# Which blocks of the expert table are formed early, and block 0 taken in ahead of the last projection

## The chip, the cores and the metric

The kernel runs on one core of a Trainium2 chip. The metric is the device time of one execution in microseconds; lower is better. The core has a matrix engine (TensorE, PE in the rows, which starts its weight loads as PEld), a vector engine (VectorE, DVE), an activation engine (ScalarE, ACT), a general engine (GpSimd, POOL) and SyncE (SP), which mostly issues DMAs. Each runs its own list of instructions in order and waits for the others by semaphores.

## What is computed

Three layers over 32 sequences of 256 frames of 64 values. The first joins five neighbouring frames, multiplies by a weight and normalises over all tokens; 252 tokens of 128 channels remain of each sequence, 8064 in all. The second is attention of 16 heads over a window of 13 tokens. The third is a mixture of eight experts, of which each token takes two.

```python
def _L0_ffn_ref(x, Wg, bg, W1, b1, W2, b2):
    xf = x.reshape(B * S, H)
    logits = xf @ Wg + bg
    probs = jax.nn.softmax(logits, axis=-1)
    _, top_idx = jax.lax.top_k(probs, TOP_K)
    mask = jnp.any(top_idx[:, :, None] == jnp.arange(NUM_EXPERTS)[None, None, :], axis=1)
    comb = probs * mask.astype(probs.dtype)
    out = jnp.zeros_like(xf)
    for e in range(NUM_EXPERTS):
        h = jax.nn.gelu(xf @ W1[e] + b1[e])
        y = h @ W2[e] + b2[e]
        out = out + comb[:, e:e + 1] * y
    return out.reshape(B, S, H)
h = _L0_tok_ref(x, L0_tok_W, L0_tok_b, L0_tok_gamma, L0_tok_beta)
h = h + _L0_attn_ref(_layernorm(h, axis=-1), L0_attn_qkv_w, L0_attn_qkv_b, L0_attn_rpb, L0_attn_proj_w, L0_attn_proj_b)
h = h + _L0_ffn_ref(_layernorm(h, axis=-1), L0_ffn_Wg, L0_ffn_bg, L0_ffn_W1, L0_ffn_b1, L0_ffn_W2, L0_ffn_b2)
```

## The kernel before

**Attention** runs over 16 chunks of 504 tokens (over_chunks, L379), in a software pipeline whose order is written out by hand in the four functions called attention (L700 GpSimd, L982 TensorE, L1268 ScalarE, L1747 VectorE). In iteration c, TensorE spreads the probabilities of chunk c over the channels in eight groups g (spread, L853), in each group an upper and a lower half (p_hi, p_lo; L858); other work stands between the groups (between, L983). VectorE multiplies each group by the values (weigh, L1551). TensorE waits for the groups in turn (s_pv), as it has two pairs of banks for them. Then follow the scores of chunk c + 1 (L841, L847), the gate logits of chunk c - 1 (L963) and the output projection of chunk c (project, L942 and L944), which ScalarE takes over (new_tokens, L1197). VectorE or GpSimd add up the products ahead of the projection (L422). For chunk 15 VectorE does both halves of that.

**The gate.** The gate picks two experts for each token: logits, a softmax, two picks (L1588 to L1648), then the rank of each token within its expert (ranks, L975 to L979), its slot (slot_step, L1656 to L1679) and two scattered stores of the token's row into that expert's region of slots in HBM (send, L672; eight scatters of each chunk on GpSimd). The chunks are gated in pairs up to chunk 11 and alone from chunk 12 on (GATED): group 6 is chunk 12, group 9 is chunk 15.

**The expert stage** works on 49 blocks of 384 rows (over_blocks, L384, iterations -3 to 51). A table gives each block its expert and first row. It is built in two parts by some twenty small VectorE steps, each waiting for the one before (step), and small matmuls: in the kernel before the first eight blocks come from the counts of the first 14 chunks (KNOWN), within iteration 15, and each carries a level, the number of chunks that must have been sent before it may be read (LEVELS, landed at L676). The rest of the table is made within the first blocks.

For a block SyncE reads the first row through a small DMA and a register (L546, L550) and loads the block (L558). TensorE transposes it (block_transposes, L1042). ScalarE and VectorE split it in two halves (xh at L1352, xl at L1852). Twelve matmuls form the inner products in banks 0 to 3 (inner, L1054 to L1056). GELU is ScalarE's (L1363), the halves of its result are VectorE's and ScalarE's (L1857, L1865, L1370). Then come 36 matmuls (outer, L1068 to L1072), their evacuation (L1839) and a scatter of the results on GpSimd (L730, three for a block). VectorE copies the result rows' ids (L1847); from block 4 on that waits until the scatter four blocks earlier has landed. GpSimd starts the scatters after the last send, the eight pads behind the regions and a wait for all of them. Finished chunks are fetched, weighted and added while later blocks run (FETCH_AT, SCALED_AT, ADDED_AT).

Of the kernel before, what the change touches and what calls it, by code (L numbers as in the profile page):

```python
# [70 lines left out]

Q_BANK = {n: 5 if n == 1 else 1 for n in range(NC)}
# [20 lines left out]
ROUND_UP = 2.0 ** 23  # L93

# [9 lines left out]
def tower(nc, x, tok_W, tok_b, tok_gamma, tok_beta, qkv_w, qkv_b, rpb, proj_w, proj_b,  # L104
          Wg, bg, W1, b1, W2, b2, out):
    ctx = ExitStack()
    with ctx:
# [112 lines left out]
        tb_vals = sb("tb_vals", [SEGS, 6])  # L220
        tb_counts = sb("tb_counts", [TT, len(LEVELS), KNOWN * NE], F16)
        tb_full = sb("tb_full", [SEGS, len(LEVELS)])
        tb_late = sb("tb_late", [1, len(LEVELS), EARLY])
        tb_need = sb("tb_need", [1, EARLY])
# [4 lines left out]
        tab_row = sb("tab_row", [1, NB, 2], I32)  # L229
        gelu_table = sb("gelu_table", [1, 1])  # L230
        first_row = [sb(f"first_row{i}", [1, 2], I32) for i in range(2)]
# [103 lines left out]
        s_tb_counts = sem("s_tb_counts")  # L335
# [109 lines left out]
        EARLY_NEW, EARLY_HAS, TABLE_EARLY = 8, 14, 22  # L445
        REST_NEW, REST_HAS, TABLE = 5, 10, 22 + 15
        RANKS = 320
        GS = 15
        SLS = 6
        ROUTES = 16 * TOP * TPC  # L450
# [11 lines left out]
        def _(sp):  # L462
# [74 lines left out]

            def load_block(b, u, inside):  # L540
                if inside(3):
                    n = b + 3
                    if n == EARLY:
                        sp.wait_ge(s_table, TABLE)
                    width = 2 if n < EARLY else 1
                    sp.dma_start(first_row[n % 2][:, 0:width], tab_row[0:1, n, 0:width]).then_inc(s_row[n % 2], 16)  # L546
                if inside(2):
# [47 lines left out]
        def _(pool):  # L595
# [104 lines left out]
            def attention(c, par, inside):  # L700
# [38 lines left out]
        def _(pe):  # L739
# [143 lines left out]
            def table_counts(groups):  # L883

                n = NE * groups
                pe.wait_ge(s_slot, SLS * groups)
                if groups == KNOWN:
                    pe.wait_ge(s_tb_counts, 1)
                else:
                    pe.wait_ge(s_table, TABLE_EARLY)  # L890
                    pe.wait_ge(s_tab_pad, 1)
                for col, upto in enumerate((1, 0)):
                    nc.tensor.matmul(bank[7][0:n, col:col + 1],
                                     counted[:, upto:upto + groups, :].rearrange("p i e -> p (i e)"), ones16[:, 0:1],
                                     start=True, stop=True)
                if groups == KNOWN:
                    for i in range(len(LEVELS)):
                        nc.tensor.matmul(bank[7][0:n, 4 + i:5 + i], tb_counts[:, i, :], ones16[:, 0:1], start=True, stop=True)
                nc.tensor.matmul(bank[7][0:n, 2:3], tb_expert[:, 0:n], ident[0:1, 0:1], start=True, stop=True
                                 ).then_inc(s_total, 1)  # L900

            def table_ends(groups, done):

                n = NE * groups
                pe.wait_ge(s_table, done)
                nc.tensor.matmul(bank[7][0:n, 3:4], tb_upto[0:n, 0:n], tb_new[0:n, :], start=True, stop=True
                                 ).then_inc(s_total, 1)

            def table_rows(groups, done):

                n = NE * groups
# [1036 lines left out]
```

## Time and profile before

| | |
|---|---|
| median of 3 runs | 738.99 us (737.82 to 741.63) |
| the profiled execution | 739.99 us |
| its span, first to last instruction | 737.7 us |
| mean granted TensorE clock | 0.937 |
| busy: PE, DVE, ACT, POOL | 625.7, 630.2, 423.8, 535.4 us |

Times in the rows are microseconds from the start of the span. The granted clock is 1.00 at 2.4 GHz and 0.50 at 1.2 GHz. A timeline merges neighbouring instructions of a kind; what stands in brackets is the idle time of the engine ahead of them and what ended it. Attention ends, and the expert stage begins, between 458 and 500 us.

### The profile page before, as it was taken

The numbers are of one execution on the slowest core, as the hardware profiler recorded it, in microseconds if no ns is written. First come the engines' busy times: TensorE is split into PE (matmuls) and PEld (weight loads), VectorE is DVE, ScalarE is ACT, GpSimd is POOL, SyncE is SP. The second block draws the span as 40 slices with busy tenths as digits, with TensorE's granted clock in tenths as the row PEclk, the third lists the DMA queues.
The fourth block names the chain that finished last, engine by engine and source line by source line (L and its number), as shares of the span: only waits on it lengthen the run. The fifth ranks groups of instructions, "written<-read, shape, count | busy, mean of one in ns | idle before, by whom it ended". The sixth has DMA issues, their size and how long they took to land.

```text
span 737.7 us, 16175 instructions
## 1 busy us (share of the span) xinstructions
PE 625.7 (85%) x5095; PEld 414.3 (56%) x5095; DVE 630.2 (85%) x1275; ACT 423.8 (57%) x1001; POOL 535.4 (73%) x487
## 2 busy tenths in 40 slices
PE   6876659998989889988899878849999999999980
PEld 3434225554556455554555445636788877777760
DVE  4755978999999899999999998847888999999985
ACT  3459733455534564445543443046777899998871
POOL 5546963663898878988889878666777777767673
PEclk9996978999999999999999988769999999999995
DMA  6534210000000110001100016225433565556624
GB/s 189 163 113 133 86 58 1 1 1 1 26 18 16 30 30 19 19 23 30 29 18 16 27 30 258 65 74 160 107 93 97 158 176 151 146 143 171 169 70 127
DMA packets 76656, 59.79 MB, mean 81 GB/s; under 512 B 8654, under 2 KB 70711, under 8 KB 76064
## 3 DMA queue, kind: packets, MB, share of 16 engines
q1 hardware_dynamic: 65216, 40.34, 19.7%
q0 software_dynamic: 11360, 18.43, 8.3%
q8 instruction: 44, 0.72, 0.4%
q14 instruction: 36, 0.29, 0.1%
HBM read 31.80 MB, written 28.30 MB: 81 GB/s over the span
## 4 chain that ended last, share of the span: by engine, by line
PE 45%; DVE 38%; ACT 6%; issue 5%; DMA 3%; POOL 1%; DVEq 0%; SPq 0%; POOLq 0%; ACTq 0%
DVE qk L1512 9%; PE banks L858 9%; DVE chan L1551 6%; PE banks L847 4%; PE banks L1054 3%; PE banks L1056 3%; PE banks L1055 3%; PE banks L1070 3%; PE banks L1068 3%; PE banks L1072 3%; DVE banks L1528 2%; DVE mx L1526 2%; PE banks L1042 2%; DVE p_lo L1542 2%; DVE sm L1533 2%
## 5 line engine op out<-in xcount | busy, mean ns | idle before, releaser
L422 POOL TENSOR_TENSOR chan<-chan 128x504 f32<-128x504 f32 (+1 forms) x87 | 139.2, 1622 | 53.7 <-DVE chan L1551 51.2
L1551 DVE TENSOR_TENSOR chan<-banks,v 128x819 f32<-128x819 f32 x128 | 125.5, 1005 | 16.9 <-PE banks L858 13.8
L672 POOL DMA_INDIRECT slots<-xrow,idx x96 | 96.0, 999 | 34.2 <-issue 33.6
L1363 ACT ACTIVATE chan<-banks,cols 128x384 f32<-128x384 f32 x196 | 103.9, 583 | 13.1 <-PE banks L1056 10.4
L1865 DVE SCALAR_TENSOR_TENSOR chan<-chan 128x384 f16<-128x384 f32 x196 | 104.5, 554 | 3.1 <-ACT chan L1370 0.9
L1068 PE MATMUL banks<-qk,chan 128*128 x588 | 101.2, 219 | 0.8 <-DVE chan L1865 0.8
L1072 PE MATMUL banks<-qk,chan 128*128 x588 | 101.2, 219 | 0.0
L1070 PE MATMUL banks<-qk,chan 128*128 x588 | 101.1, 219 | 0.0
L858 PE MATMUL banks<-p_hi,head_expand 128*128 128x504 f16 (+1 forms) x256 | 68.2, 360 | 37.6 <-ACT p_hi L1181 22.6
L1512 DVE TENSOR_TENSOR qk<-banks,k 128x2772 f32<-128x2772 f32 (+1 forms) x32 | 93.9, 2936 | 3.7 <-ACT q_copy L1242 3.7
L730 POOL DMA_INDIRECT results<-bias,ids x72 | 77.9, 1082 | 25.3 <-issue 21.9
L942 PE MATMUL banks<-proj_sb,chan 128*126 128x128 f32 x640 | 84.5, 280 | 1.8 <-DVE chan L422 1.8
L858 PE MATMUL banks<-p_lo,head_expand 128*128 128x504 f16 (+1 forms) x256 | 72.1, 372 | 9.5 <-DVE p_lo L1542 9.5
L942 PEld LDWEIGHTS banks<-proj_sb,chan 128*126 128x126 f32 x640 | 77.5, 193 | 2.4 <-DVE chan L422 1.9
L1054 PE MATMUL banks<-q_copy,qk 128*128 128x384 f16 x196 | 64.8, 331 | 4.1 <-issue 3.7
L1055 PE MATMUL banks<-xnT,qk 128*128 128x384 f16 x196 | 64.7, 330 | 0.0
L1056 PE MATMUL banks<-q_copy,qk 128*128 128x384 f16 x196 | 64.7, 330 | 0.0
L1185 ACT ACTIVATE banks<-banks 128x819 f32<-128x819 f32 x16 | 13.4, 837 | 86.0 <-DVE banks L1528 86.0
L858 PEld LDWEIGHTS banks<-p_hi,head_expand 128*128 128x128 f16 x256 | 18.5, 103 | 77.8 <-DVE chan L1551 38.8
L1068 PEld LDWEIGHTS banks<-qk,chan 128*128 128x128 f16 x588 | 57.5, 98 | 4.1 <-issue 0.9
L1070 PEld LDWEIGHTS banks<-qk,chan 128*128 128x128 f16 x588 | 57.5, 98 | 3.1
L1072 PEld LDWEIGHTS banks<-qk,chan 128*128 128x128 f16 x588 | 57.5, 98 | 0.0
(247 smaller groups left out, 1490.4 us busy)
## 6 DMA issues: line engine op xcount, KB each, us to landing
pool_mem<-slots SPq DMA_DIRECT2D x49, 198.0 KB
qk<-results SPq DMA_DIRECT2D x32, 252.0 KB
pool_mem<-in_L_ffn_W_dram SPq DMA_DIRECT2D x16, 256.0 KB, 3.2
w_halves<-pool_mem SPq DMA_DIRECT2D x32, 128.0 KB, 2.1
out_dram<-tokens SPq DMA_DIRECT2D x16, 252.0 KB
qk<-in_x_dram SPq DMA_DIRECT2D x15, 256.0 KB, 4.2
qk<-w_halves SPq DMA_DIRECT2D x1, 3072.0 KB, 12.8
slots<-pad POOLq DMA_DIRECT2D x8, 198.0 KB, 3.5
```

The lines of the kernel that those rows point to most:

```text
L422: return eng.tensor_tensor(into, into, more, ALU.add)
L672: pool.indirect_dma_start(out=slots, out_offset=bass.IndirectOffsetOnAxis(ap=idx[i % 4][:, j, at + t:at + t + 1], axis=0), in_=xrow[j][buf ...
L858: ins = nc.tensor.matmul(dst, head_expand[:, ROWS[g], :], part[:, j0:j0 + nj, :], start=first, stop=not first)
L942: nc.tensor.matmul(dst, pv[:, CT * j + TT * t:CT * j + TT * t + TT], proj_sb[:, :], start=(j == SUMS[0]), stop=False)
L1054: nc.tensor.matmul(dst, hi, xh[par][:, :], start=True, stop=False)
L1068: nc.tensor.matmul(dst, act_hi[par][:, a:a + 128], hi, start=(i == 0), stop=False)
L1070: nc.tensor.matmul(dst, act_hi[par][:, a:a + 128], lo, start=False, stop=False)
L1072: ins = nc.tensor.matmul(dst, act_lo[par][:, a:a + 128], hi, start=False, stop=(i == FC - 1))
L1363: nc.scalar.activation(act32[u % 2][:, BLK * i:BLK * i + BLK], bank[i][:, 0:BLK], ACT.Gelu_apprx_tanh, bias=b1_c[:, bass.ds(e * FC + i, 1) ...
L1512: V.tensor_tensor(view(qk[par], C, L * b, [CT, KS - JP[c]], [1, L]), view(banks, C, 512 * Q_BANK[c] + L * b, [0, KS - JP[c]], [1, L]), vie ...
L1551: V.tensor_tensor(view(pv, C, SUB * g, [CT, KS], [1, SUB]), by_key(4 + 2 * (g % 2)), view(v[par], C, LP * b + SUB * t, [1, KS], [1, SUB]), ...
L1865: V.scalar_tensor_tensor(act_lo[par][:, BLK * i:BLK * i + BLK], act32[par][:, BLK * i:BLK * i + BLK], HSCALE, act_hi[par][:, BLK * i:BLK * ...
```

## The change

The first eight blocks are now those that twelve chunks fill completely (rounded down where it was rounded up), so one semaphore value for "the first twelve chunks are in slots" takes the place of the levels. Their table is made an iteration earlier, in iteration 14. Block 0 is loaded, transposed (into bank 2, behind g = 4 of chunk 15), split and multiplied by W1 within iteration 15, ahead of the last projection; block 1 is transposed ahead of the ranks of chunk 15. The gates of the last two chunks use other banks, since banks 0 to 3 then hold block 0's inner products. The rest of the table takes off what the early blocks have taken (tb_taken, tb_gone).

```diff
-KNOWN = GATE_OF[NC - 3] + 1
-LEVELS = (NC - 5, NC - 4, NC - 3)
-NEEDED = [(TOP * CT * (GATED[GATE_OF[c]][-1] + 1) + NE * (BLK - 1)) // BLK for c in range(NC)]
+GT_BANK = [5 if g == NC - 1 else 0 for g in range(NC)]
+LG_BANK = [5 if g >= NC - 2 else 0 for g in range(NC)]
+RANK_BANK = [{NC - 2: 7, NC - 1: 6}.get(cs[0], 3) for cs in GATED]
+KNOWN = GATE_OF[ALONE - 1] + 1
+SENT_KNOWN, SENT_ALL = 1, 2
+NEEDED = [max((TOP * CT * (GATED[GATE_OF[c]][-1] + 1) + NE * (BLK - 1)) // BLK, EARLY + NE) for c in range(NC)]
...
             sp.wait_ge(s_table, TABLE_EARLY)
+            sp.wait_ge(s_level, SENT_KNOWN)
...
-                    if n < EARLY:
-                        level = nc.sync.value_load(first_row[n % 2][0:1, 1:2], min_val=1, max_val=len(LEVELS) + 1)
-                        wait_alone(sp, s_level, level)
-                    elif n == EARLY:
-                        sp.wait_ge(s_level, len(LEVELS) + 1)
+                    if n == EARLY:
+                        sp.wait_ge(s_level, SENT_ALL)
...
                 if inside(-2) and c - 2 >= ALONE:
                     send(c - 2)
-                    if c - 3 in LEVELS:
+                    if c - 3 == ALONE - 1:
                         landed(c - 3)
...
+            def early_counts():
+                n = NE * KNOWN
+                pe.wait_ge(s_slot, SLS * KNOWN)
+                pe.wait_ge(s_v, NC)
...
+            def early_ends():
+                n = NE * KNOWN
+                pe.wait_ge(s_table, EARLY_NEW)
+                nc.tensor.matmul(bank[1][0:n, EARLY_AT + 3:EARLY_AT + 4], tb_upto[0:n, 0:n], tb_new[0:n, :],
+                                 start=True, stop=True).then_inc(s_total, 1)
...
+            def block_transposes(b, buf):
+                pe.wait_ge(s_xb[buf], 4 * (b - buf) + 16)
+                wait(pe, s_xl, b)
+                if b == 0:
+                    pe.wait_ge(s_sc, SMS * NC)
+                for t in range(SPT):
+                    ins = nc.tensor.transpose(bank[X_BANK(b)][:, 128 * t:128 * t + 128], xb[buf][:, t, 0:C], ident[:, :])
+                ins.then_inc(s_xbT, 1)
...
+                    if g == 2 and c - 2 == NC - 1:
+                        block_transposes(1, 1)
                     if g in (2, 3) and c - 2 in ENDS_WITH:
                         ranks(ENDS_WITH[c - 2], g == 2)
...
+                    if g == 4 and c == NC - 1:
+                        block_transposes(0, 0)
...
                 if inside(1):
                     scores(c + 1)
+                if c == NC - 2:
+                    early_counts()
                 if inside(-1):
                     gate_logits(c - 1)
+                if c == NC - 2:
+                    early_ends()
+                if c == NC - 1:
+                    pe.wait_ge(s_whalves, 32)
+                    pe.wait_ge(s_table, TABLE_EARLY)
+                    held["inner"] = expert_of(0)
+                    inner(0, 0, held["inner"])
                 if inside(0):
                     project(c)
+                if c == NC - 2:
+                    early_rows()
...
+                    if j == 1 and g == NC - 1:
+                        rows_transposed(g)
...
+                if c == NC - 1:
+                    upper_input(0)
-                if inside(-1):
+                if inside(-1) and c - 1 < NC - 1:
                     rows_transposed(c - 1)
...
+            V.tensor_reduce(tb_each[:, :], view(ident, KNOWN * NE, 0, [1, NE], [NE, KNOWN]), AX.X, ALU.add
+                            ).then_inc(s_same, 1)
+            dve.wait_ge(s_same, 1)
+            V.tensor_copy(tb_same[:, :].rearrange("p (i e) -> p i e", e=NE), view(tb_each, KNOWN * NE, 0, [0, NGR], [1, NE])
+                          ).then_inc(s_same, 1)
...
+                    if c == NC - 1 and g == 6:
+                        lower_input(0, 0)
...
                 if inside(1):
                     softmax_less_max(c + 1)
+                if c == NC - 2:
+                    early_new()
...
                 if inside(1):
                     softmax_scale(c + 1)
-                if c == NC - 1:
-                    table_new(KNOWN, 1)
-                    assert n[0] == EARLY_NEW
-                    table_has(KNOWN, 2)
+                if c == NC - 2:
+                    early_has()
                     assert n[0] == EARLY_HAS
...
                 if inside(0) and c < NC - 1:
                     residual_shift(c)
+                if c == NC - 2:
+                    early_taken()
+                    early_blocks()
+                    assert n[0] == TABLE_EARLY
```

early_new has five steps, early_has five, early_taken two and early_blocks four. In the kernel before, the same parts of the table stood in iterations 15 and 16, with 8, 6 and 8 steps.

## Rows read from the trace of the kernel before

**Rows 1.** The page: the chain of work that ended last, shares by engine
```profile
PE 45%; DVE 38%; ACT 6%; issue 5%; DMA 3%; POOL 1%; DVEq 0%; SPq 0%; POOLq 0%; ACTq 0%
```
**Rows 2.** Busy time by stretch: PE, PEld, DVE, ACT, POOL, then clock, DMA share, GB/s
```profile
480.00:490.00 10.00, 3.54 (x22) 2.85 (x18) 4.89 (x32) 5.66 (x16) 4.69 (x6) 0.68 0.16 37
```
**Rows 3.** Timeline of VectorE, iterations 14 and 15: start, length, what, idle before
```profile
448.57 1.02 DVE L1528 TENSOR_TENSOR banks<-banks,mx 128x819 f32<-128x819 f32 x1
...
454.30 0.88 DVE L1565 BATCH_NORM_STATS2 gst<-tokens 126x6 f32<-126x128 f32 x4 [1.16 <-ACT tokens L1197]
...
458.48 1.93 DVE L1551 TENSOR_TENSOR chan<-banks,v 128x819 f32<-128x819 f32 x2
...
467.13 1.00 DVE L1551 TENSOR_TENSOR chan<-banks,v 128x819 f32<-128x819 f32 x1
...
474.80 0.14 DVE L1692 TENSOR_SCALAR tb_m<-banks 64x2 f32<-64x2 f32 x1
...
476.33 0.15 DVE L1701 TENSOR_TENSOR tb_new<-tb_m 64x1 f32<-64x1 f32 x1
```
**Rows 4.** Timeline of TensorE, iterations 14 and 15
```profile
448.10 1.34 PE L942 MATMUL banks<-proj_sb,chan 128*126 128x128 f32 x10
...
459.55 0.87 PE L858 MATMUL banks<-p_hi,head_expand 128*128 128x504 f16 x2 [0.89 <-DVE chan L1551]
...
463.74 0.53 PE L858 MATMUL banks<-p_hi,head_expand 128*128 128x504 f16 x2
...
467.75 1.04 PE L963 MATMUL banks<-wg_sb,gxT 128*126 128x8 f32 x8 [0.67 <-ACT gxT L1225]
...
471.04 2.50 PE L942 MATMUL banks<-proj_sb,chan 128*126 128x128 f32 x10 [1.80 <-DVE chan L422]
...
479.36 0.38 PE L944 MATMUL banks<-tokens,add_rows 127*126 127x128 f32 x2
```
**Rows 5.** Timeline of ScalarE, behind the projection of chunk 14
```profile
453.67 0.60 ACT L1197 ACTIVATE tokens<-banks 126x512 f32<-126x512 f32 x1 [1.58 <-PE banks L944]
```
**Rows 6.** Timeline of GpSimd: last scatter of chunk 12, first of 14, first of results
```profile
465.57 0.98 POOL L672 DMA_INDIRECT slots<-xrow,idx  x1 [0.30 <-issue]
...
484.11 0.98 POOL L672 DMA_INDIRECT slots<-xrow,idx  x1 [4.09 <-issue]
...
513.61 1.03 POOL L730 DMA_INDIRECT results<-k,ids  x1 [4.58 <-DMA slots<-pad]
```
**Rows 7.** Timeline of SyncE: the row numbers of blocks 0, 1; block 0's load
```profile
484.72 1.32 SPq L546 DMA_DIRECT2D first_row<-tab_row  x2
488.12 0.43 SPq L558 DMA_DIRECT2D pool_mem<-slots  x1
```
**Rows 8.** The register load of a row number: ns min, median, max
```profile
L550 SPq TENSOR_LOAD <-first_row x49: 449/730/1142, 486.5 to 692.4; - x49
```
**Rows 9.** Stretches of a quarter microsecond: length, clock, DMA share, GB/s
```profile
490.75:491.00 0.25, 0.50 0.78 224
```
**Rows 10.** Timeline of TensorE: block 0's transposes and inner products, inner(1), outer(0)
```profile
493.08 0.88 PE L1042 MATMUL banks<-ident,pool_mem 128*128 128x128 f32 x3
...
496.28 0.50 PE L1054 MATMUL banks<-q_copy,qk 128*128 128x384 f16 x1
...
501.04 0.33 PE L1054 MATMUL banks<-q_copy,qk 128*128 128x384 f16 x1
...
502.99 0.22 PE L1068 MATMUL banks<-qk,chan 128*128 x1
```
**Rows 11.** Timeline of VectorE: lower half of block 0's input; block 4's ids
```profile
494.58 0.56 DVE L1852 SCALAR_TENSOR_TENSOR xnT<-banks,q_copy 128x384 f16<-128x384 f32 x1 [0.87 <-ACT q_copy L1352]
...
519.17 0.20 DVE L1847 COPY ids<-pool_mem 128x3 int32<-128x3 int32 x1 [0.75 <-DMA results<-k,ids]
```
**Rows 12.** Stretches: busy PE, clock, DMA share, GB/s, first part of the last projection
```profile
471.00:476.50 5.50, 5.46 (x24) 0.50 0.17 48
```
**Rows 13.** Timeline of VectorE in the prologue
```profile
23.41 0.68 DVE L1410 SCALAR_TENSOR_TENSOR qk<-banks,qk 128x512 f16<-128x512 f32 x1
```

More of the change, by code:

```diff
@@ L980, in ranks, with inner @@
                                      ).then_inc(s_rank, 1)
+            def block_transposes(b, buf):
[6 more added lines that the diff above has]
+                ins.then_inc(s_xbT, 1)
+            def inner(b, par, e):
+                pe.wait_ge(s_xl, b + 1)
+                for i in range(FC):
+                    if b == 0 and i == FC - 1:
+                        pe.wait_ge(s_slot, SLS * (NGR - 3) + 1)
+                    wait(pe, s_gelu, FC * (b - 1) + i + 1)
+                    of_expert = (slice(None), bass.ds(e, 1), slice(C * i, C * i + C))
+                    hi, lo = (w[of_expert].rearrange("p a c -> p (a c)") for w in (w1_hi, w1_lo))
+                    dst = bank[i][:, 0:BLK]
+                    nc.tensor.matmul(dst, hi, xh[par][:, :], start=True, stop=False)
+                    nc.tensor.matmul(dst, hi, xl[par][:, :], start=False, stop=False)
+                    nc.tensor.matmul(dst, lo, xh[par][:, :], start=False, stop=True
+                                     ).then_inc(s_h, 1)
@@ new lines, in outer @@
+            def outer(b, par, e):
+                pe.wait_ge(s_split, FC * b + FC)
+                wait(pe, s_ev, b - 1)
+                for t in range(SPT):
+                    for i in range(FC):
+                        of_expert = (slice(None), bass.ds(e, 1), slice(C * i, C * i + C))
+                        hi, lo = (w[of_expert].rearrange("p a c -> p (a c)") for w in (w2_hi, w2_lo))
+                        a = BLK * i + 128 * t
+                        dst = bank[5 + par][:, 128 * t:128 * t + 128]
+                        nc.tensor.matmul(dst, act_hi[par][:, a:a + 128], hi,
+                                         start=(i == 0), stop=False)
+                        nc.tensor.matmul(dst, act_hi[par][:, a:a + 128], lo,
+                                         start=False, stop=False)
+                        ins = nc.tensor.matmul(dst, act_lo[par][:, a:a + 128], hi,
+                                               start=False, stop=(i == FC - 1))
+                ins.then_inc(s_y, 1)
@@ L1348, in experts @@
             def experts(b, u, inside):
-                if inside(1):
-                    act.wait_ge(s_xbT, b + 2)
-                    wait(act, s_h, FC * b)
-                    nc.scalar.activation(xh[(u + 1) % 2][:, :], bank[4][:, 0:BLK], ACT.Copy, scale=XSCALE
-                                         ).then_inc(s_xh, 1)
+                if inside(1) and b >= 0:
+                    upper_input(b + 1)
                 if inside(0):
@@ new lines, in early_blocks @@
+            def early_blocks():
+                dve.wait_ge(s_total, 3)
+                experts_of, first_of = (bank[1][0:1, EARLY_ROWS + EARLY * j:EARLY_ROWS + EARLY * j + EARLY] for j in range(2))
+                e, u = tb_e[0:1, 0:EARLY], tb_u[0:1, 0:EARLY]
+                step(V.tensor_scalar(tab_e[:, 0:EARLY], experts_of, float(NE), float(NE - 1), ALU.add, ALU.min))
+                step(V.tensor_scalar(e, experts_of, float(NE), float(REGION), ALU.add, ALU.mult))
+                step(V.tensor_tensor(u, first_of, tb_id[0:1, 0:EARLY], ALU.add))
+                step(V.scalar_tensor_tensor(tab_row[:, 0:EARLY], u, float(BLK), e, ALU.mult, ALU.add))
@@ L1891, in experts @@
                     lower(b, u % 2, 0)
-                if inside(1):
+                if inside(1) and b >= 0:
                     lower_input(b + 1, (u + 1) % 2)
```

274 lines of the change are left out of this document (126 added, 148 removed).

## The prediction

> **What bounds the kernel now.** I read the views from coarse to fine. The chain of work that ended last is shared by TensorE and VectorE, 45% and 38% [rows 1]: two engines hand work back and forth, and a delay on either moves the end. The busy time by stretch then shows where the diff could gain. Between attention and the expert stage TensorE is busy for 3.54 of 10 us, at a mean granted clock of 0.68 [rows 2]. So the change aims at a real hole, of some 10 us. What matters is how it fills the hole, and what it puts ahead of it, so I went on in order of time through chunks 14 and 15 on each engine, then through the queues that block 0's input passes.
>
> In chunk 15 VectorE weighs the eight groups of tokens from 458.48 to 468.13 us, fed by TensorE, which has finished the fifth group (g = 4) at 463.8, where the sixth starts [rows 3, 4]. The last projection starts at 471.04, waiting for VectorE's sums, and ends at 479.74 [rows 4]. From there a chain through ScalarE, the gate of chunk 15 and GpSimd's sends leads to the first scatter of results at 513.61 [rows 6]. At 519.17 VectorE's copy of block 4's ids waits for the landing of that scatter [rows 11]. So the expert stage's early blocks are paced by GpSimd, not only by TensorE. All sums below are shifts of these times.
>
> **Part 1: the table ahead of the projection of chunk 14.** The new early_ends stands on TensorE between the logits of chunk 13 and project(14), and waits for early_new on VectorE, which stands behind softmax_less_max(15). That reduction's second step runs from 448.57 to 449.6 [rows 3]. Table steps wait for each other; eight of them start between 474.80 and 476.33, 0.22 each [rows 3]. Five steps: 449.5 + 1.1 = 450.6. A short pass of two matmuls takes 0.38 (that at 479.36 [rows 4]): 451.0. Project(14) started at 448.10 [rows 4], so it is held for 2.9 us. Nothing covers this: behind it on ScalarE stand new_tokens(14) at 453.67 and then the copy of p_hi(15) [rows 5], and on VectorE the statistics of chunk 14 already wait 1.16 us for new_tokens, with p_lo(15) and the rest of the gate behind them [rows 3]. early_new and early_has (ten steps, 2.2 us) lie inside this hold. The last six steps (early_taken, early_blocks, 1.3 us) come just ahead of weigh(15), which starts with no wait in the trace: they are added in full. Weigh(15) starts 4.2 us later, at 462.7; g = 4 is done on TensorE at 468.0.
>
> **Part 2: block 0 in the middle of chunk 15.** block_transposes(0) stands behind g = 4 and needs block 0 in SBUF. Its load needs s_level, raised by landed(11), which stands on GpSimd behind send(12). That send ends at 465.57 + 0.98 = 466.55 [rows 6]. Nothing in part 1 touches it: ahead of it stand send(11) and GpSimd's sums for chunk 14, which the diff leaves alone. SyncE then reads the row number: from its first issue to the load of block 0 passed 3.4 us (484.72 to 488.12 [rows 7]), in which one more register was loaded than now, 0.73 us by the median of the same kind [rows 8]. So 2.7 us, with 0.3 for the semaphores: load at 469.6. The load issued at 488.12 had DMA traffic until about 491.0 [rows 9], 3.0 us: block 0 lands at 472.6. TensorE, in order, stands still from 468.0 to 472.6, and with it VectorE's last three groups. **This stall of 4.6 us swallows the 4.2 of part 1**, as its end is set by GpSimd alone. What is left in front of the landing can vary: 0.1 to 1.0 for the semaphore (1.0 is the length of a send), 2.4 to 3.4 for the row, 2.6 to 3.4 for the data, so 471.6 to 474.4.
>
> From the end of g = 4 to the end of weighing took 468.13 - 463.8 = 4.3 us at full clock. Now come on top three transposes, 0.9 at half clock, and lower_input(0) on VectorE ahead of the last group, 0.5 [rows 10, 11]: 472.6 + 0.9 + 4.3 + 0.5 = 478.3. After such a stall the clock is at its lower level (1.2 GHz): two matmuls took 0.87 us at 459.55, against 0.53 at full clock at 463.74 [rows 4]; a group has two such pairs, so up to 2.0 more for three groups. I take half, 479.4, a shift of 11.3 us (10.2 to 12.2).
>
> **Part 3: inner(0) ahead of project(15).** Before: from 468.13 to the projection's end 11.6 us, of which 2.9 waited for sums and then half the clock: 471 to 476.5 ran at 0.50 [rows 12]. After: the logits 1.0 (1.04 at full clock, at 467.75), a register load 0.4, inner(0) 2.0 (501.04 to 503.0 for the same twelve matmuls), the projection 5.5 (448.10 to 453.67, where ScalarE takes it over): 8.9 if the clock is up [rows 4, 5, 10]. With logits and inner(0) at half clock it is 3.0 more, 11.9. The twelve dense matmuls are the part that helps: they fill the wait for the sums and warm the array for the projection. I take 10.2, between the two but nearer to the warm one, since some six dense microseconds of TensorE lie ahead of it; against that, the old logits at 467.75 and the idle 1.80 us behind them were followed by the lower clock. Projection's end: 479.4 + 10.2 = 489.6, **9.9 us late**. Ends: 478.3 + 8.9 = 487.2 (7.5 late), 480.3 + 11.9 = 492.2 (12.5), and 15 with half of the projection at the lower clock too.
>
> The Trainium skill (TensorE: Matmul & The Clock Gate, Part 1: The HAM clock gate) says that the throttled clock is the default and that only lasting activity releases it. By that rule the logits' sparse columns after the stall would leave inner(0) at half clock, and the projection would end at 491 rather than 489.6; by the rows, where the clock was full in the old logits at 467.75 and half in the projection behind them [rows 4, 12], it is open which it meets; both lie within the forecast's own range.
>
> **Part 4: behind the projection.** The gate of chunk 15 moves to bank 5 and its transposed copy ahead of the second set of rows: 0.4 to 0.9 us less on that side chain, not on GpSimd's. The sends of chunks 14 and 15, the pads and the wait for all of them hang on the projection's end exactly as before: send(14) started 4.4 us behind it, at 484.11 [rows 6]. Hence the first scatter of results moves by 9.9 us. The expert blocks start with inner(0) done: from 496.28 to inner(1) at 501.04 4.8 us fall away [rows 10], but inner(1) now runs in the cold place, 1.9 us longer, so the lead is 2.9 us. At block 4 VectorE waits for scatter 0, as it already did for 0.75 us [rows 11]; there **the lead is turned into a wait**. From block 4 on everything is 9.9 us late. The number of blocks stays 49 and their order costs nothing; fetches of chunks 0 and 1 move three blocks on, between work that has room for them: 0.
>
> **Part 5: the prologue.** Two small VectorE steps (tb_each, tb_same) stand ahead of the fifth lower_frames, which started at 23.41 without a wait [rows 13]: 2 x 0.22 = 0.4 us, added.
>
> **Sum**, against the profiled execution's own time of 739.99 us (span 737.7 and 2.3 around it): 739.99 + 9.9 + 0.4 = 750.3. The median of the runs is 738.99, 1.0 less; so I forecast 749.3.
>
> **Rivals.** (a) *GpSimd doesn't pace the early blocks.* The lead of 2.9 us is kept: 746.4. For it: TensorE has the larger share of the chain [rows 1]. Against: the visible wait at 519.17. (b) *The load comes in time.* If level, row and data took under some 1.5 us in all, TensorE wouldn't stall; then only part 1's 4.2 and 1.2 of new work in the weighing stay: 473.5 + 8.9 to 11.9, the projection ends 2.7 to 5.7 late, 743.4 in the middle. Against: the three prices above are all from rows. (c) *The other side, faster.* Neither the load nor the table holds TensorE: the table's steps fit in the idle of VectorE (1.16 ahead of its statistics) and weighing ends at 469.9; the warm chain of 8.9 then ends at 478.8, 0.9 early, and with the lead of 2.9 and the prologue's 0.4 the time is 735.6, at best near 734. Its place is the hole ahead of project(15), its price the half clock of the old projection (3 us); it decides from the point at which block 0 lands before g = 4 ends, 464 to 468. Against: landed(11) can't be earlier than 466.55. (d) *It does little*: the moved gate and warm clock give back what the stalls take, 739 to 742; this would need both stalls under half their price.
>
> **How the numbers follow.** Forecast 0.60, (a) 0.19, (b) 0.08, (c) 0.06, (d) 0.07. A change of 0.5% (3.7 us) is about what a measurement of this kernel can tell. Above 742.7: forecast, (a), and most of (b), 0.84; below 735.3: 0.05, the faster part of (c); within: 0.11. The range runs from the lower part of (a) and (b), 743.4, to 15 late with a small rest for the tail, 754; the late end of the landing (474.4) lies inside it. It leaves out (c), (d), half of (b), and the extreme of the clock.
>
> **What would show it.** Right: three transposes of block 0 with several microseconds of idle before them, whose releaser is the load; landing near 472.6; project(14) starting about 2.9 us late; the gap between the fifth and sixth weighing of chunk 15 near 5 us; first scatter near 523.5; a wait of some 3 to 4 us at block 4's ids on VectorE. Wrong: transposes without idle (then b or c), no longer wait at block 4 (then a), a projection of chunk 15 of over 8 us (then the upper end). The forecast falls if the semaphore for the first twelve chunks rises earlier than GpSimd's send(12) allows, which only the trace of after can show.

## The result, and the profile after

The changed kernel took 756.15 us in the median of 4 runs (754.31 to 758.64), beside 738.81 us (737.82 to 741.63, 4 runs) before: a ratio of 1.0230, 95% interval 1.0197 to 1.0263. It is 17.3 us slower. The forecast was 749.3, with a range up to 754.0. The profiled execution took 754.31 us, 14.3 more than that of before; the rest of this section explains those 14.3.

The page of after: the span, and the chain of work that ended last by engine.
```profile
span 752.2 us, 16139 instructions
...
PE 44%; DVE 37%; ACT 6%; issue 6%; DMA 3%; POOL 2%; POOLq 1%; DVEq 0%; SPq 0%; ACTq 0%
```
The chain has hardly changed since [rows 1]. Shares don't tell where 14 us went, so the reading goes by positions: the same instruction of both traces, and how much later it starts in after (its shift). In chunk 14, ahead of the edit, GpSimd's sums start within 0.1 us of each other, so the positions can be subtracted.

**Chunks 14 and 15.** Timeline of TensorE of after: the table's matmul and the projection of chunk 14, block 0's transposes, the logits, the first inner product, the last projection.
```profile
450.37 0.32 PE L903 MATMUL banks<-tb_new,tb_upto 48*48 48x1 f32 x2 [1.70 <-DVE tb_new L1750]
450.62 2.50 PE L962 MATMUL banks<-proj_sb,chan 128*126 128x128 f32 x10
...
470.50 0.55 PE L1013 MATMUL banks<-ident,pool_mem 128*128 128x128 f32 x3 [0.21 <-DMA pool_mem<-slots]
...
475.62 1.02 PE L984 MATMUL banks<-wg_sb,gxT 128*126 128x8 f32 x8 [1.66 <-DVE chan L1603]
476.74 0.33 PE L1025 MATMUL banks<-q_copy,qk 128*128 128x384 f16 x1
...
480.20 1.43 PE L962 MATMUL banks<-proj_sb,chan 128*126 128x128 f32 x10
```
Timelines of ScalarE, then VectorE, of after: tokens of chunk 14, the statistics that wait for them, weigh(15), tokens of chunk 15.
```profile
459.11 0.60 ACT L1236 ACTIVATE tokens<-banks 126x512 f32<-126x512 f32 x1 [6.63 <-PE banks L964]
...
485.86 0.60 ACT L1236 ACTIVATE tokens<-banks 126x512 f32<-126x512 f32 x1 [4.57 <-PE banks L964]
```
```profile
459.81 0.87 DVE L1617 BATCH_NORM_STATS2 gst<-tokens 126x6 f32<-126x128 f32 x4 [5.26 <-ACT tokens L1236]
...
464.93 0.15 DVE L1776 SCALAR_TENSOR_TENSOR tab_row<-tb_u,tb_e 1x8 int32<-1x8 f32 x1
465.12 3.04 DVE L1603 TENSOR_TENSOR chan<-banks,v 128x819 f32<-128x819 f32 x3
...
474.48 1.00 DVE L1603 TENSOR_TENSOR chan<-banks,v 128x819 f32<-128x819 f32 x1
```
Project(14) starts 2.5 us late (450.62 against 448.10 [rows 4]). But it ends, where ScalarE takes it over, 5.4 us late (459.11 against 453.67 [rows 5]). The clock of after by stretch, over project(14), its first part, inner(0) and project(15), says why (columns as in [rows 2]):
```profile
450.60:459.10 8.50, 8.50 (x54) 8.37 (x52) 3.63 (x12) 0.74 (x3) 6.37 (x8) 0.64 1.00 410
450.60:456.00 5.40, 5.40 (x27) 5.39 (x26) 3.63 (x12) 0.74 (x3) 4.18 (x5) 0.50 1.00 409
476.70:480.20 3.50, 3.46 (x12) 1.84 (x13) 3.43 (x6) 0.00 (x0) 2.89 (x3) 0.56 0.18 49
480.20:485.90 5.70, 5.70 (x54) 5.70 (x53) 3.22 (x17) 0.27 (x2) 4.35 (x5) 0.97 0.18 49
```
Behind the wait the projection ran 5.4 us at 0.50, the 1.2 GHz level: 8.5 us instead of 5.5. With the last six table steps (463.95 to 465.08) weigh(15) starts 6.6 us late (465.12 against 458.48 [rows 3]). Block 0 then hardly holds TensorE, 0.21 us, and the last projection ends 6.1 us late (485.86 against 479.8, the first tokens behind it).

Timeline of SyncE of after: the row numbers of blocks 0 and 1, block 0's load. Below it GpSimd's last scatter of chunk 12, first of 14, and first of results.
```profile
465.11 1.29 SPq L553 DMA_DIRECT2D first_row<-tab_row  x2
467.80 0.43 SPq L562 DMA_DIRECT2D pool_mem<-slots  x1
```
```profile
465.44 0.98 POOL L676 DMA_INDIRECT slots<-xrow,idx  x1 [0.30 <-issue]
...
490.18 0.98 POOL L676 DMA_INDIRECT slots<-xrow,idx  x1 [3.12 <-issue]
...
520.70 1.03 POOL L734 DMA_INDIRECT results<-k,ids  x1 [5.43 <-DMA slots<-pad]
```
SyncE starts 0.03 us after the table is done (465.08), though the last scatter of chunk 12 only begins at 465.44. The semaphore of the level was up already. The row takes 2.7 us to the load, the data 2.6 more to the release.

**The expert stage.** VectorE of after, copies of the ids of blocks 3 and 4, and TensorE around block 4:
```profile
515.86 0.16 DVE L1924 COPY ids<-pool_mem 128x3 int32<-128x3 int32 x1
525.60 0.17 DVE L1924 COPY ids<-pool_mem 128x3 int32<-128x3 int32 x1 [6.13 <-DMA results<-k,ids]
```
```profile
527.25 0.87 PE L1013 MATMUL banks<-ident,pool_mem 128*128 128x128 f32 x3 [4.75 <-DVE xnT L1819]
```
```profile
525.00:531.00 6.00, 3.59 (x12) 1.84 (x13) 4.42 (x12) 1.49 (x3) 4.75 (x5) 0.50 0.27 79
```
Block 3 is 1.1 us late (514.81 before), though the last projection was 6.1 late: the work on block 0 that was done ahead has won a lead of 5 us. Block 4 is 6.4 late (519.17 [rows 11]), so the lead has become a wait, of 6.13. TensorE idles 4.75 us in it and comes back at half clock, at which it forms block 4's inner products; by block 8 the shift is 8.1 us (543.78 against 535.65). There it stays up to block 24 (612.46 against 604.49).

Then comes a second loss. VectorE of after at blocks 24 and 25, ScalarE's weighing of finished chunks there, and SyncE's fetches of chunks 0 to 3:
```profile
612.46 0.16 DVE L1924 COPY ids<-pool_mem 128x3 int32<-128x3 int32 x1
612.53 0.68 DVE L1947 TENSOR_TENSOR tokens<-tokens,qk 126x512 f32<-126x512 f32 x1
617.60 0.69 DVE L1947 TENSOR_TENSOR tokens<-tokens,qk 126x512 f32<-126x512 f32 x1 [4.39 <-ACT qk L1427]
621.69 0.16 DVE L1924 COPY ids<-pool_mem 128x3 int32<-128x3 int32 x1
```
```profile
606.61 1.28 ACT L1427 ACTIVATE qk<-qk,weight 126x128 f32<-126x128 f32 x4
...
610.90 2.44 ACT L1427 ACTIVATE qk<-qk,weight 126x128 f32<-126x128 f32 x8
...
616.28 2.46 ACT L1427 ACTIVATE qk<-qk,weight 126x128 f32<-126x128 f32 x8
```
```profile
596.26 0.88 SPq L571 DMA_DIRECT2D qk<-results  x2
...
600.58 0.89 SPq L571 DMA_DIRECT2D qk<-results  x2
...
604.86 1.90 SPq L571 DMA_DIRECT2D qk<-results  x2
...
609.40 0.83 SPq L571 DMA_DIRECT2D qk<-results  x2
```
Block 25 is 12.2 us late (609.47 before), block 31 is 15.0 late, the last block 15.1. Four fetches stand in four successive iterations, where before two stood at 575.33 and 579.65 and two at 597.38 and 601.42. So ScalarE weighs two chunks in one iteration, twice, and VectorE waits 4.39 us for it. The account of the profiled execution is thus 6.1 (to the last projection's end), 2.0 more up to block 8, and 7.0 at blocks 25 to 31, 15.1 at the last block, of which 0.8 comes back behind it.

### The profile page after: what moved, and what is told of

Read it like the earlier page. It is cut to its first block, busy times and chain, and to the rows that moved or that the text cites. A ratio compares the mean times of both kernels' runs of the same rounds, so it can differ in the third digit from the quotient of the medians.

```text
span 752.2 us, 16139 instructions
## 1 busy us (share of the span) xinstructions
PE 629.7 (84%) x5086; PEld 416.1 (55%) x5086; DVE 629.1 (84%) x1272; ACT 425.0 (57%) x1001; POOL 538.1 (72%) x487
## 4 chain that ended last, share of the span: by engine, by line
PE 44%; DVE 37%; ACT 6%; issue 6%; DMA 3%; POOL 2%; POOLq 1%; DVEq 0%; SPq 0%; ACTq 0%
DVE qk L1564 9%; PE banks L862 8%; DVE chan L1603 6%; PE banks L851 4%; PE banks L1025 4%; PE banks L1027 3%; PE banks L1026 3%; PE banks L1041 3%; PE banks L1043 3%; PE banks L1039 3%; DVE banks L1580 2%; DVE mx L1578 2%; DVE p_lo L1594 2%; DVE sm L1585 2%; PE banks L1013 2%
## 5 line engine op out<-in xcount | busy, mean ns | idle before, releaser
L1025 PE MATMUL banks<-q_copy,qk 128*128 128x384 f16 x196 | 66.8, 341 | 5.0 <-issue 4.6
L1026 PE MATMUL banks<-xnT,qk 128*128 128x384 f16 x196 | 66.5, 339 | 0.0
L1027 PE MATMUL banks<-q_copy,qk 128*128 128x384 f16 x196 | 66.4, 339 | 0.0
## 6 DMA issues: line engine op xcount, KB each, us to landing
qk<-w_halves SPq DMA_DIRECT2D x1, 3072.0 KB, 12.3
```

What stands on the lines that cost most here:

```text
L1025: nc.tensor.matmul(dst, hi, xh[par][:, :], start=True, stop=False)
```

## The experiments

Ratios are to the kernel before, measured beside each group on one chip. The time origins of the profiles differ: GpSimd's sums for chunk 14 start at 440.22 before, at 440.13 after, and between 437.95 and 444.07 in the runs below, whatever the edit. So I compare intervals within a profile, or take this start off.

**First group: the two losses apart.** The clamp of NEEDED is the one line that moves the fetches, and it works in the kernel before as well.
```diff
-NEEDED = [(TOP * CT * (GATED[GATE_OF[c]][-1] + 1) + NE * (BLK - 1)) // BLK for c in range(NC)]
+NEEDED = [max((TOP * CT * (GATED[GATE_OF[c]][-1] + 1) + NE * (BLK - 1)) // BLK, EARLY + NE) for c in range(NC)]
```


> The kernel before with one line of the change alone: NEEDED is at least 16, so chunks 0 and 1 are fetched at iterations 22 and 23 instead of 19 and 20, next to chunks 2 and 3 at 24 and 25. Theory (the pile-up of four fetches costs the second part of the loss, seen in the trace of after as a shift that goes from 8.0 to 15 us between blocks 22 and 32): 6 to 8 us slower than before, about 745.5, nothing moved ahead of block 20. Rival (the second part comes from the early blocks' order or from GpSimd's later start, and not from the fetches): within 1 us of before, 739.

Measured: 746.67 us (745.45 to 747.99), ratio 1.0084 (1.0062 to 1.0105). That is 6.1 us above the 740.57 of before in this group. The shift of the ids stays near 2.2 (1.9 to 2.4, the difference of origins) up to block 24 and is 9.3 at block 31. The same wait of 4.39 us stands at the same place. One line of the diff, without any of the rest, costs 6 to 7 us. VectorE of this run:
```profile
611.78 0.69 DVE L1875 TENSOR_TENSOR tokens<-tokens,qk 126x512 f32<-126x512 f32 x1 [4.39 <-ACT qk L1380]
```

The opposite, in the changed kernel: the two fetches two blocks earlier.
```diff
-FETCH_AT = [n + 6 + c % 2 for c, n in enumerate(NEEDED)]
+FETCH_AT = [n + 6 + c % 2 - 2 * (c < 2) for c, n in enumerate(NEEDED)]
```


> After with the fetches of chunks 0 and 1 two iterations earlier (20 and 21), so that no two chunks are weighted and added in one iteration; nothing else. Theory: the second part of the loss (about 7 us) is gone, the first (8.0 us from block 6 on) stays: 747 to 750. Rival: 755, as after.

Measured: 747.61 us (744.48 to 749.45), ratio 1.0082 (1.0055 to 1.0109). VectorE of this run adds with no wait, and the shift is 12.3 at block 24 and 12.0 at block 31 (its origin is some 4 us later):
```profile
612.55 0.69 DVE L1947 TENSOR_TENSOR tokens<-tokens,qk 126x512 f32<-126x512 f32 x1
...
616.85 0.69 DVE L1947 TENSOR_TENSOR tokens<-tokens,qk 126x512 f32<-126x512 f32 x1
```
The second loss hangs on the position of the fetches alone.

The first loss: early_ends not ahead of project(14) but within it, behind its first quarter (the loop over b), as the kernel before had it for its own table.
```diff
                 for b in range(CB):
+                    if c == NC - 2 and b == 1:
+                        early_ends()
...
-                if c == NC - 2:
-                    early_ends()
```


> After with the early_ends matmul moved between the two halves of the projection of chunk 14; nothing else. Theory: the projection of chunk 14 starts at 448 instead of 450.6 and runs at full clock, weighing of chunk 15 starts at about 459.8 instead of 465.1, the first scatter of results at about 715 less 200, that is 515.3 instead of 520.7, and the time falls by 5 us, to about 750. If the level semaphore rises only when the last scatter of chunk 12 has ended (466.4), SyncE's first read of a row number stays at 466.5 or later and TensorE waits for block 0, and less than 3 us are won; if it rises when GpSimd's sequencer has handed its work on, the read starts with the table, near 459.8. Rival (the hold is covered by something later): 755.

Measured: 752.13 us (750.00 to 755.64), ratio 1.0160 (1.0121 to 1.0199). The projection of chunk 14 now runs through at full clock, and the matmul of the table waits for nothing:
```profile
449.77 1.34 PE L964 MATMUL banks<-proj_sb,chan 128*126 128x128 f32 x10
...
452.58 0.25 PE L903 MATMUL banks<-tb_new,tb_upto 48*48 48x1 f32 x2
```
```profile
449.00:455.70 6.70, 6.67 (x58) 6.34 (x58) 6.13 (x20) 1.58 (x4) 5.18 (x6) 1.00 0.90 319
```
So the wait of 1.70 us and the half clock behind it belong together. The wait for block 0 is now visible, at 1.16 us: less delay ahead brings TensorE to the load sooner. That takes part of the gain back: GpSimd's first scatter of results starts at 518.55, not at the 515.3 that was expected (1.1 us of this is the later origin).

Both edits together:

> Both edits of the two runs before: spaced fetches and early_ends inside the projection of chunk 14. If the two losses are separate and add up: 755 - 7 - 5 = 743. If GpSimd's first scatter of results still paces block 4, the shift from block 6 on is 2 to 3 us against before, 741 to 743; if the lead of the expert stage could be kept, below 738.

Measured: 744.60 us (743.07 to 747.14), ratio 1.0067 (1.0043 to 1.0091), a little above the expected 741 to 743. TensorE of this run at block 0, and the stretch of the groups behind it:
```profile
467.23 0.90 PE L1015 MATMUL banks<-ident,pool_mem 128*128 128x128 f32 x3 [1.73 <-DMA pool_mem<-slots]
```
```profile
467.00:475.00 8.00, 6.88 (x27) 4.18 (x27) 4.99 (x11) 1.07 (x2) 0.23 (x1) 0.63 0.31 76
```
Project(14) now takes 5.9 us (447.73 to 453.67), 0.4 more than before. Weigh(15) starts 6.05 us behind its end, where before it was 4.81: the 1.2 us of the last table steps. But the weighing itself takes 14.1 us (459.72 to 473.79), 4.4 more than before. TensorE's stall for block 0, 1.73 us, is back, and the lower clock around it lasts longer: it was at 0.50 from 460 us on, ahead of the stall, as it was in the early groups before, and it stays there until 472.9. In the run without this stall, below, it is back at 1.00 by 466. This is the mechanism of part 2 of the prediction, but in small and in another kernel.

SyncE's first row number is here at 461.07. The table is done at 459.69, 1.4 us sooner, so here the read waited for the semaphore of the level. Yet the last scatter of chunk 12, behind which the increment stands, ends only at 465.64: the semaphore doesn't wait for the end that the trace shows.

**Second group: who turns the lead into a wait.** In the combined version, GpSimd's wait for pads and last sends stands behind the results of blocks 0 and 1 instead of ahead of them; block 8 and later still wait for it.
```diff
             pad_regions(nc.gpsimd, range(NE))
-            pool.wait_ge(s_pads, 16 * NE)
-            pool.wait_ge(s_pad_last, 16)
-            landed(NC - 1)
...
+                if b == 3:
+                    pool.wait_ge(s_pads, 16 * NE)
+                    pool.wait_ge(s_pad_last, 16)
+                    landed(NC - 1)
```


> e4_both with one more edit: GpSimd issues the eight pads as before but waits for them, and for the last sends, only behind the results of blocks 0 and 1. Blocks 0 to 7 are full in this kernel and need neither. Theory (block 4's ids wait for the landing of scatter 0, and that is what pins the expert stage to GpSimd): the first scatter of results 4 to 5 us earlier, the wait of 3.85 us at block 4 gone, and the time 3.5 to 4.5 us below e4_both, that is 740 to 741. Rival (TensorE and VectorE pace the stage, the wait is made up for later): no difference from e4_both, 744.6.

Measured: 738.43 us (736.18 to 746.49), ratio 1.0002 (0.9971 to 1.0034), 0.65% below the run with both edits. GpSimd's first scatter of results, and VectorE at block 4:
```profile
513.19 1.03 POOL L731 DMA_INDIRECT results<-k,ids  x1 [0.30 <-issue]
```
```profile
518.83 0.17 DVE L1925 COPY ids<-pool_mem 128x3 int32<-128x3 int32 x1 [0.31 <-DMA results<-k,ids]
```
The same edit on the changed kernel alone:

> The changed kernel with the late wait for the pads alone; hold of the projection of chunk 14 and crowded fetches stay. Theory: the wait of 6.1 us at block 4 falls to about 1, the shift of blocks 6 to 22 from 8.0 to about 3 us, and the time is 5 us below the changed kernel, about 750 to 751. Rival (the 8 us come from the hold itself, whichever engine carries it): no difference.

Measured: 747.85 us (743.50 to 749.97), ratio 1.0133 (1.0097 to 1.0168). The wait at block 4 is 0.17 us instead of 6.13:
```profile
516.86 0.23 DVE L1925 COPY ids<-pool_mem 128x3 int32<-128x3 int32 x1 [0.17 <-DMA results<-k,ids]
```
Both confirm it: the wait at block 4 is GpSimd's queue, and it is what cost the lead. Counted from GpSimd's sums for chunk 14, block 8 of this run is 0.3 us late, beside 8.2 in the changed kernel. Not all of that is the edit's work: ahead of it, project(14) took 7.0 us here (448.44 to 455.46) and not 8.5, though it stood behind the same wait, of 1.81 us. How long the lower clock lasts behind such a wait differs between runs of the same code.

Then block 0's transposes two groups later, where the load has come, on top of the combined version with the late wait for the pads:
```diff
-                    if g == 4 and c == NC - 1:
+                    if g == 6 and c == NC - 1:
                         block_transposes(0, 0)
...
-                    if c == NC - 1 and g == 6:
+                    if c == NC - 1 and g == 7:
                         lower_input(0, 0)
```


> e5 with block 0's transposes behind the seventh group (g = 6) instead of the fifth, and its lower half split behind the eighth. Block 0 landed at 467.2 in e4_both, where TensorE stood still for 1.73 us before the transposes. Theory (the stall on the load costs what is left of the first loss): no wait for the load, the last weighing ends 2 to 3 us earlier and the time is 2 to 3 us below e5. Rival (the split of block 0 is now late and holds the inner products and the projection): no gain over e5, or up to 1 us lost.

Measured: 732.63 us (731.79 to 735.64), ratio 0.9924 (0.9901 to 0.9946): faster than both kernels, and 5.8 us below the combined version with the late wait alone (738.43), where 2 to 3 were expected. TensorE of this run no longer waits at block 0, and the last projection runs at full clock:
```profile
466.25 0.49 PE L1016 MATMUL banks<-ident,pool_mem 128*128 128x128 f32 x3
```
```profile
472.00:477.60 5.60, 5.56 (x50) 5.36 (x48) 4.86 (x17) 0.24 (x2) 4.38 (x5) 1.00 0.19 54
```
And, from the version of the first group with both edits, the order of the inner product and the projection turned back:
```diff
+                if inside(0):
+                    project(c)
                 if c == NC - 1:
...
                     inner(0, 0, held["inner"])
-                if inside(0):
-                    project(c)
```


> e4_both with block 0's inner products behind the projection of chunk 15 instead of ahead of it. Theory (the inner products fill the wait for the sums and keep the clock up for the projection): the projection starts about 1 us later than the logits' end plus the wait for the sums, partly at half clock, and ends within 1 us of where it ends in e4_both, so the time is within 1 us, 744 to 746. Rival (the clock would be up anyway): the projection ends 1 to 2 us earlier and so does the kernel, 743.

Measured: 743.97 us (741.87 to 747.67), ratio 1.0083 (1.0049 to 1.0118), beside 1.0067 (1.0043 to 1.0091) with inner(0) ahead. The projection of this run starts behind a wait and half of it runs at the lower clock:
```profile
474.28 1.49 PE L964 MATMUL banks<-proj_sb,chan 128*126 128x128 f32 x10 [1.55 <-DVE chan L426]
...
475.99 2.34 PE L964 MATMUL banks<-proj_sb,chan 128*126 128x128 f32 x10
```
It takes 7.2 us from its start to ScalarE's tokens, against 5.5 with inner(0) ahead. So inner(0) does keep the clock up for the projection, but it also takes 2 us ahead of it. Counted from GpSimd's sums for chunk 14, the projection ends 0.4 us later than with inner(0) ahead, and in time the two orders can't be told apart.

**Third group: what the gain is made of.** Is it the late wait for the pads alone (first, on the kernel before), or the earlier projection alone (second, the combined version with the wait for the pads back in its old place)? The combined version ran again beside them.

> The kernel before with one edit: GpSimd waits for the pads and for the last sends behind the results of blocks 0 and 1, not ahead of them. Question: does the gain of the combined version come from this edit alone? In the kernel before, the first scatter of results waited 4.58 us for the pads, but VectorE's copy of block 4's ids waited only 0.75 us. Theory (the early blocks are then paced by TensorE and VectorE, and the wait of 0.75 is all that the edit can take away): 738 to 738.5, a ratio of 0.999, no difference that can be measured. Rival (GpSimd's scatters pace more than that one wait shows): the gain would be that of the combined version, 732 to 734.

Measured: 738.20 us (735.60 to 740.33), ratio 0.9994 (0.9973 to 1.0014). No difference: the theory holds.

> The combined version (table end inside the projection of chunk 14, fetches spaced, block 0's transposes two groups later) without the late wait for the pads. Theory: the early lead of some 6 us is then lost again at block 4, which waits for the first scatter behind the pads, and the scatter itself comes as early as the last projection does: with the projection's end 4.9 us ahead of that of the version with the transposes behind the fifth group, the first scatter is some 5 us earlier than there (511.5) and the time 739.5 to 740. Rival (the lead survives): 733.

Measured: 741.05 us (737.28 to 741.96), ratio 1.0024 (1.0006 to 1.0042). The lead is lost again at block 4, as expected, and a little more than expected: GpSimd's first scatter starts at 514.80, not 511.5 (its origin is 1.2 us later than that of the version from which 511.5 was worked out).
```profile
519.70 0.17 DVE L1924 COPY ids<-pool_mem 128x3 int32<-128x3 int32 x1 [6.15 <-DMA results<-k,ids]
```


> The combined version once more, on the same chip as the two others: 732 to 733 us, a ratio of 0.990 to 0.994, if the gain is that of the kernel and not of a chip.

Measured: 735.75 us (733.04 to 737.75), ratio 0.9958 (0.9938 to 0.9979). The gain is there again, and its size is uncertain between 0.2% and 1.0% over the two measurements. Each half alone gives nothing; together they gain. Block 4 starts 5.0 us before that of the run with late pads alone (514.23 against 519.25); 1.7 of this is the difference of origins, so 3.3 are won.

**Last: the second loss, taken apart.** ScalarE weighs chunk 2's first part in the same iteration as chunk 1's first, as its fourth weighing. VectorE's addition waits for a count, TOP * c + j + 1, which is 5 for it. (For chunk 1's second part, the fifth weighing, the count is 4 and so too low; the wait for 5 ahead of it on VectorE covers that.)
```diff
+SCALED_ORDER = sorted(SCALED_AT, key=lambda cj: (SCALED_AT[cj], cj))
+SCALED_BY = {cj: i + 1 for i, cj in enumerate(SCALED_ORDER)}
...
-                dve.wait_ge(s_first, TOP * c + j + 1)
+                dve.wait_ge(s_first, SCALED_BY.get((c, j), TOP * c + j + 1))
```


> The changed kernel with one edit: VectorE's additions of finished chunks wait for as many weighings as ScalarE has really put in order up to theirs. After the change ScalarE weighs chunk 2's first part behind chunk 1's first, in the same iteration, as its 4th weighing, while VectorE's addition of it waits for a count of 5, so for a weighing of the next iteration, behind the next block's GELUs. Theory (that wait, 4.39 us in the profile, is the step of 4.2 us at block 25; the rest of the loss there is ScalarE's crowding by eight weighings in two iterations instead of four): the step at block 25 falls to under 1 us, the slower growth up to block 31 (some 2.8 us) stays, the time is 751.5 to 752.5 against 756. Rival 1 (the whole second loss hangs on it): 748, as with spaced fetches. Rival 2 (the crowding alone does it, and the wait only shows it): no difference, 755 to 756.

Measured: 749.64 us (748.35 to 751.63), ratio 1.0128 (1.0101 to 1.0155), 2 us below what the theory said. VectorE of this run, the same two additions:
```profile
612.65 0.69 DVE L1949 TENSOR_TENSOR tokens<-tokens,qk 126x512 f32<-126x512 f32 x1
613.49 0.69 DVE L1949 TENSOR_TENSOR tokens<-tokens,qk 126x512 f32<-126x512 f32 x1 [0.15 <-ACT qk L1429]
```
The shift goes from 8.1 at block 24 to 8.5 at block 25 (12.2 in the changed kernel), then to 11.1 at block 31 (15.0). So 3.7 to 3.9 of the 7 us are a wait for the wrong weighing, one iteration on and behind the next block's GELUs. The other 3 us stay. ScalarE is busy without a gap over these blocks (25.00 of the 25 us from 601 on; before, 23.29 of the 25 us that begin 8 us earlier), so I read them as crowding on ScalarE. That is argued and not shown: only the spaced fetches, which take both away, bear on it. The median lies between the theory's and rival 1's 748; the positions in the profile speak for the theory.
```profile
sum 25.00, PE 23.73 PEld 18.92 DVE 23.98 ACT 25.00 POOL 17.05; mean PE 4.75 PEld 3.78 DVE 4.80 ACT 5.00 POOL 3.41
```

## Why the prediction was wrong

The direction was right; the size was outside the range. The step that failed is in part 4: **"fetches of chunks 0 and 1 move three blocks on, between work that has room for them: 0"**. They moved into the iterations just ahead of those of chunks 2 and 3, and cost 7.0 us in the profile (6.1 by the clamp alone on the kernel before). I looked at the fetches as DMAs. What they carry along, the weighings on ScalarE and the additions on VectorE with their counted semaphore, I neither placed nor costed. The constants of before and after could have been written out by hand: SCALED_AT was 18 to 21 and then 23 to 26, and became 21 to 26 with two weighings each at 23 and 24.

The other steps, in order:

- **Part 1, project(14) held for 2.9 us**: 2.5, right. But the term "weigh(15) starts 4.2 us later" was too small: 6.6. The projection behind the wait ran partly at half clock, 8.5 us instead of 5.5. I charged the lower clock to the projection of chunk 15, and not to this one, though both are the same matmuls behind a wait of nearly 2 us (1.70 and 1.80). So project(14) ended 5.4 us late, and the last six table steps came on top with 1.2 (predicted 1.3).
- **Part 2, the stall of 4.6 us for block 0**: 0.21. Of the chain of prices, the row (2.7) was right and the data nearly (2.6 against 3.0); the start was wrong. I put the semaphore at 466.55 + 0.3, the end of GpSimd's last scatter of chunk 12. SyncE read at 465.11, and in the version with the earlier table at 461.07. The landing was 470.4, not 472.6, and g = 4 ended later than predicted. The stated condition for the fall of this step ("if the semaphore for the first twelve chunks rises earlier than GpSimd's send(12) allows") came true. The end of weighing came 7.4 us late (475.48), not 11.3.
- **Part 3, from the end of weighing to the end of the projection 10.2 us**: 10.35, right, though divided otherwise: inner(0) at a clock of 0.56, the projection at 0.97. The projection's end came 6.1 us late instead of 9.9, by the error of part 2. For inner(0) I had weighed a half clock against a full one. The trace has both: the logits ahead of it took 1.02 us, as at full clock, and the clock was at 1.00 up to 477.1, within the third of its twelve matmuls. Then it fell to 0.50, and it was back at 1.00 by 480.6, with TensorE busy without a gap from 476.7. The Trainium skill (TensorE: Matmul & The Clock Gate, Part 1: The HAM clock gate) says that the throttled clock is the default and that activity releases it. The trace agrees in that the clock rose again behind these busy 3.8 us. But it had not stayed down since a stall, as I had read from that rule: it was up in the logits and fell within inner(0).
- **Part 4, the lead lost at block 4**: right in mechanism. The lead was bigger and so was the wait (6.13 against "some 3 to 4"), and the first scatter moved by 7.1 instead of 9.9. What I missed is that TensorE comes out of this wait at half clock (0.50 from 525 to 531), another 1.7 us up to block 8. In the two runs with late pads, without the wait, the shift grows by 0.3 to 0.5 from block 4 to block 8. Rival (a), that GpSimd doesn't pace the early blocks, is refuted by the two runs with late pads.
- **Part 5, the prologue 0.4**: not to be told. Chunk 14 starts at the same time within 0.1 us in these two profiles, but over all runs its start varies by 6 us.

For the first part, then, I expected 10.3 and it was 8.1: an overestimate by two errors that partly cancelled, an underrated project(14) and an overrated block 0. With the 7.0 of the fetches the sum is 15.1 us at the last block, against 10.3. Of the rivals, (b) described the traffic around block 0 best, but its 743.4 (743.6 by its own terms) rested on the same wrong zero. Had the fetches cost 7 in the sum, (b) would have given 750.4 and the forecast 756.3. The latter is near the measured 756.15, by luck: for the profiled execution it would be 757.3, and that took 754.31.

What stays open: why the median of the changed kernel lies 1.8 us above its profiled execution, while that of before lies 1.2 below; four runs each don't tell. With it goes that the ratios show more than the profiles: against the ratio of the changed kernel, the spaced fetches gain 10.9 us and the counts in order 7.5, while the positions account for 7 to 8 and 2 to 4. The changed kernel was not measured again beside them.

## What to carry to other kernels

When a diff changes a constant from which a schedule is computed, write the schedule out for both values and count, for each iteration, what lands on every engine; a counted semaphore is only right as long as the producer's order is that of the counts, and an order that crosses costs a wait although the result is the same. A lead that is won on one engine is worth nothing until the next queue in line is moved too: here the earlier projection alone and the later pads alone gave nothing (1.0024 and 0.9994), and together 0.9924 and 0.9958. A short wait ahead of a dense run of matmuls is to be costed with part of the run at the lower clock, not with the wait alone: here 1.7 us of waiting brought 3.0 more, and in another run of the same code 1.5.

## What the runs showed of the hardware

- GpSimd's increment of a semaphore, placed in its program behind eight indirect DMAs and waits for earlier ones, released SyncE's read 4.6 us before the last of these DMAs ended in the trace (461.07 against 465.64 in the version with both edits). In the changed kernel, where the table was the later of the two, the read began 0.3 us before that last DMA did (465.11 against 465.44). In the seven runs whose table was done sooner, the read starts 5.25 to 5.44 us after the first of the eight. The records of the scatters show when they were carried out, not when the engine's program passed them.
- A wait of 1.70 us on TensorE was followed by 5.4 us at a granted clock of 0.50 with TensorE busy throughout; the same projection without the wait ran at 1.00. Waits of 1.81 us (the changed kernel with late pads) and 1.55 us (inner(0) behind the projection) were followed by some 3 us at 0.50. A wait of 4.75 us at block 4 was followed by 0.50 as well. After inner(0), with logits and a wait of 1.66 us ahead of it, the clock was back at 0.97 for the projection.
